# Scores of a chunked linear attention from four 32-row tiles of the array, with PSUM laid out anew

## The chip, the cores and the metric

One Trainium2 chip, a kernel on its 8 cores in one launch. Every core runs the same program: cores 2b and 2b+1 compute the layers of batch entry b alike, and share its last part by halves of the tokens. The time is the device time of the slowest core in microseconds (us). All data are f32.

## The reference, cut to what matters

Batch 4, 512 tokens, 128 features. A pooled-key attention block and a sign-weight layer come first, then four layers of causal linear attention with a GELU MLP, then a mixture of eight experts. The change touches the scores of the linear attention (16 heads of 8 features):

```python
q = elu(x @ Wq + bq) + 1;  k = elu(x @ Wk + bk) + 1;  v = x @ Wv + bv      # (B, nC, CHUNK, H, D)
KV = einsum('bnchd,bnche->bnhde', k, v);  KVcum = cumsum(KV, 1) - KV
inter = einsum('bnchd,bnhde->bnche', q, KVcum)
scores = where(tril, einsum('bnchd,bnkhd->bnhck', q, k), 0)
intra = einsum('bnhck,bnkhe->bnche', scores, v)
out = (inter + intra) / (den_inter + den_intra + eps)
x = ln(x + out @ Wo + bo);  x = ln(x + gelu(x @ W1 + b1) @ W2 + b2)
```

The kernel uses chunks of 32 tokens in place of 128, which gives the same sums.

## The kernel before

The program is written by hand, engine by engine: one block of code for PE, ACT, DVE, GpSimd (POOL) and SP each, and semaphores between them. Each engine works off its own queue in the order in which the code is written; nothing is scheduled by a tool. All weights are loaded at the start.

The four layers run as `UNITS = 8` units u: layer `u // 2`, token group `u % 2` of 256 tokens (T). Features lie on the partitions (four heads of 8 features fill 32 of them), tokens on the free axis. The unit loop of each engine is skewed: in turn u it does the attention of unit u and the layer norm and MLP of unit u-1. A turn of 2 to 7 runs so, in PE's order: key, value and query projections (L396, L407, L401), five matmuls of the identity that only keep the array busy (L332), keys to tokens (L321), norm 1 of u-1 to features (L492), states k-v (L423), up-projection of u-1 (L503), first half of the scores (L435), denominators (L443), down-projection of u-1 (L513), second half of the scores, the attention over the states before the chunk (L464), the reciprocals of the denominators to features (L451), the attention within the chunk (L474), norm 2 of u-1 to features (L522), output projection (L483). In turn 1 the key and query projections and the first half of the scores stand earlier (before L492).

Scores. A chunk n has 32 tokens. `keys_g` holds the features of the chunk's 32 keys four times, each copy masked to one head of every four (three copies by DVE, L1011, one by GpSimd, L1300). `queries_j` holds the queries spread by blocks: partitions 32j to 32j+31 have data in the columns of j only, and zeros elsewhere. Four activations on ACT (L780, `spread_queries`) write it in each unit. One full 128x128 matmul per chunk then gives scores [4 heads x 32 keys, 4 j x 32 queries] into `s_ps`, one bank for each four chunks. DVE multiplies each half by the causal mask into `probs` (L1037, `mask_scores`), the first behind `spread_last_values`, the second behind the residual sum and the statistics of the down-projection's result (L1073, `residual_sum2`).

ACT's queue in a turn: xT (L801, of the turn before), exp of keys and queries (L755, L759), value blocks (L774), keys to tokens (L768), x1T (L763), query spread (L780, four), a table load for GELU (L825), four GELUs (L785, two on each wait), a table load back (L829), inv_wide (L791), inv_T (L797). GpSimd takes the power for the layer norms (L1343), the residuals and half of the values' spread.

PSUM has eight banks of 512 columns. Before, q is in bank 0, k in 1, v, kv, the denominators and invT in 2, scores in 3 and 4, o and wo in 5, the MLP in 6 and 7. The end of the kernel (final norms, the choice of tokens for the experts, the experts) is not touched.

## Time and profile before

| | us |
|---|---|
| time, median of 3 runs | 200.43 (198.65 to 200.52) |
| span of the profiled execution, slowest core | 197.2 |
| cores' spans | 194.2 to 197.2 |
| PE, matmuls: busy | 167.9 (85%) |
| PE, weight loads: busy | 148.1 (75%) |
| DVE: busy | 152.0 (77%) |
| ACT: busy | 110.1 (56%) |
| GpSimd: busy | 92.2 (47%) |
| from one xT (L801) to the next, turns 2 to 6, starts at 72.82, 87.75, 102.57, 117.51, 132.32 | 14.93, 14.82, 14.94, 14.81 |
| share of PE, ACT, DVE in the chain that ended last | 40%, 25%, 24% |
| the scores' matmul records (128) | 17.9, 285 ns each |
| the query spread on ACT (32) | 13.1, 410 ns each |

The span runs from the first to the last instruction; the time holds what lies around it too, 3.2 us here. Busy times overlap between engines. A matmul record is one pass of an f32 matmul, which has two, each with a weight load of its own; its start is the moment of issue, and records overlap (a record of 275 ns can be followed by the next one after 111), so the busy time of a line says less than the distance between the starts. A number in brackets, as [0.53 <-ACT hidden L785], is the idle time of the engine ahead of the instruction and what ended it. The first 28 us are the first block, 28 to 148 us the eight turns, and the rest the last MLP, the final norms, the tokens' choice and the experts.

### The profile page before, as it was taken

What the parts mean: (1) busy time and instruction counts of PE and PEld (TensorE: products, weight loads), DVE (VectorE), ACT (ScalarE), POOL (GpSimd) and SP (SyncE); (2) the same over time, 40 slices, a digit from 0 to 9 for tenths busy, and PEclk for the clock granted to TensorE, in tenths of its full rate; (3) what the DMA queues carried; (4) which work ended last, traced back from release to release, by engine and by line L of the source; (5) the groups of instructions that cost most, each with busy time, mean ns of one, the idle gap of its engine ahead of it and who ended that gap; (6) DMA issues with size and microseconds to landing.
All of it is one profiled execution on the core that took longest, in us unless ns stands there. A gap on an engine that the chain in (4) does not pass through costs nothing.

```text
span 197.2 us, 5427 instructions; the slowest of 8 cores (194.2 to 197.2 us)
## 1 busy us (share of the span) xinstructions
PE 167.9 (85%) x2142; PEld 148.1 (75%) x2142; DVE 152.0 (77%) x474; ACT 110.1 (56%) x229; POOL 92.2 (47%) x205
## 2 busy tenths in 40 slices
PE   6464389698998898898898898898899999999992
PEld 6242257587986886886886886886888899999891
DVE  2587837977779969969969969969979473899962
ACT  3363246337928928928938937937923446543240
POOL 7981401814866546546546546746616434100032
PEclk9998557979999999999999999999999999999968
DMA  3998999900000000000000000000000000000000
GB/s 79 249 265 248 299 277 338 261 9 0 3 3 0 0 5 3 0 3 0 3 3 0 0 3 5 3 3 0 3 3 0 3 2 0 3 0 0 3 0 27
DMA packets 7849, 10.40 MB, mean 53 GB/s; under 512 B 1168, under 2 KB 4624, under 8 KB 7696
## 3 DMA queue, kind: packets, MB, share of 16 engines
q1 hardware_dynamic: 7824, 10.06, 17.8%
q8 instruction: 17, 0.28, 0.6%
q14 instruction: 8, 0.07, 0.1%
HBM read 9.93 MB, written 0.13 MB: 51 GB/s over the span
## 4 chain that ended last, share of the span: by engine, by line
PE 40%; ACT 25%; DVE 24%; issue 3%; POOL 3%; DMA 2%; SPq 1%; POOLq 0%; DVEq 0%
PE bank L513 8%; ACT v_blk L774 6%; ACT queries_j L780 6%; PE bank L435 5%; PE bank L464 4%; ACT L825 4%; DVE q_exp L1189 4%; DVE top_half L1186 3%; PE bank L396 3%; PE bank L474 3%; ACT hidden L785 3%; DVE bn L883 2%; DMA x_in<-in_x 2%; PE bank L332 2%; POOL rs L1343 2%
## 5 line engine op out<-in xcount | busy, mean ns | idle before, releaser
L332 PE MATMUL bank<-ident 128*128 128x128 f32 x172 | 26.7, 300 | 1.5 <-POOL ident L1254 1.5
L332 PEld LDWEIGHTS bank<-ident 128*128 128x128 f32 x172 | 24.5, 211 | 2.6 <-POOL ident L1254 1.5
L1341 POOL TENSOR_TENSOR lv<-mv,ln_eps 128x2 f32<-128x2 f32 x20 | 4.0, 198 | 36.4 <-DVE mv L886 36.4
L288 POOL COPY values_g<-v_tm 32x64 f32<-32x64 f32 x64 | 17.2, 268 | 5.1 <-POOL qk_sum L1318 1.7
L513 PE MATMUL bank<-w,hidden 128*128 128x128 f32 x128 | 16.6, 281 | 3.3 <-ACT hidden L785 3.3
L435 PE MATMUL bank<-queries_j,keys_g 128*128 128x128 f32 x128 | 17.9, 285 | 0.7 <-ACT xT L723 0.6
L513 PEld LDWEIGHTS bank<-w,hidden 128*128 128x128 f32 x128 | 15.0, 192 | 4.3 <-ACT hidden L785 4.3
L562 PE MATMUL bank<-we,hidden 128*128 128x128 f32 x128 | 18.1, 290 | 0.0
L435 PEld LDWEIGHTS bank<-queries_j,keys_g 128*128 128x128 f32 x128 | 16.5, 198 | 1.6 <-issue 1.1
L862 ACT ACTIVATE hidden<-bank 128x512 f32<-128x512 f32 x16 | 9.5, 597 | 14.0 <-PE bank L555 14.0
L555 PE MATMUL bank<-ownT,we 128*128 128x128 f32 x128 | 16.7, 276 | 0.0
L562 PEld LDWEIGHTS bank<-we,hidden 128*128 128x128 f32 x128 | 16.6, 204 | 0.0
L288 DVE COPY values_g<-v_tm 32x64 f32<-32x64 f32 x64 | 14.5, 227 | 2.0
L503 PE MATMUL bank<-x1T,w 128*128 128x256 f32 x64 | 15.9, 392 | 0.0
L555 PEld LDWEIGHTS bank<-ownT,we 128*128 128x128 f32 x128 | 15.4, 192 | 0.0
L1343 POOL TENSOR_TENSOR rs<-lv,minus_half 128x2 f32<-128x2 f32 x20 | 14.1, 703 | 1.6
L1011 DVE TENSOR_SCALAR keys_g<-kT,same_g 128x256 f32<-128x256 f32 x24 | 14.0, 638 | 0.0
L780 ACT ACTIVATE queries_j<-qT 32x256 f32<-32x256 f32 x32 | 13.1, 410 | 1.5 <-DVE qT L999 0.9
L503 PEld LDWEIGHTS bank<-x1T,w 128*128 128x128 f32 x64 | 11.5, 189 | 3.0 <-ACT x1T L763 1.5
L774 ACT ACTIVATE v_blk<-v_tm 32x256 f32<-32x256 f32 x32 | 13.1, 410 | 0.6
L785 ACT ACTIVATE hidden<-bank,cols_l 128x256 f32<-128x256 f32 x32 | 12.7, 474 | 0.1
L891 DVE TENSOR_SCALAR z<-y,mv,rs 128x128 f32<-128x128 f32 x28 | 8.4, 342 | 4.2 <-POOL rs L1343 4.2
(196 smaller groups left out, 381.7 us busy)
## 6 DMA issues: line engine op xcount, KB each, us to landing
we<-in_we SPq DMA_DIRECT2D x1, 2048.0 KB, 9.2
rows_l<-in_rows_l SPq DMA_DIRECT2D x1, 1792.0 KB, 14.3
w<-in_w SPq DMA_DIRECT2D x1, 1024.0 KB, 15.8
w_qkv<-in_w_qkv SPq DMA_DIRECT2D x1, 768.0 KB, 8.4
x_in<-in_x SPq DMA_DIRECT2D x2, 128.0 KB, 3.6
w<-in_w SPq DMA_DIRECT2D x1, 256.0 KB, 4.6
w_o<-in_w_o SPq DMA_DIRECT2D x1, 256.0 KB, 13.8
rows<-in_rows SPq DMA_DIRECT2D x1, 192.0 KB, 12.1
```

Source lines behind the costliest of these rows:

```text
L288: return eng.tensor_copy(dst[:, :, r, :, g, :], src[:, :, :, g, :])
L332: pe.matmul(banks[bank][:, 0:128], ident[:, :], ident[:, :], start=True, stop=True)
L435: mm = pe.matmul(s_ps[i][:, k * 128:(k + 1) * 128], keys_g[:, u % 2, n, :, :], queries_j[:, u % 2, n, :, :], start=True, stop=True)
L503: mm = pe.matmul(h_ps[f], w_1[:, layer(u), f * 128:(f + 1) * 128], x1T[:, u % 2], start=True, stop=True)
L513: mm = pe.matmul(y2_ps[:, t * 128:(t + 1) * 128], hidden[:, u % 2, f, t * 128:(t + 1) * 128], w_2[:, layer(u), f, :], start=(f == 0 and t ...
L555: mm = pe.matmul(u_ps[i % 3][:, f * 128:(f + 1) * 128], we_1[:, e, f * 128:(f + 1) * 128], ownT[:, g, :], start=True, stop=True)
L562: mm = pe.matmul(y_ps(i), h_e[:, i % 4, f * 128:(f + 1) * 128], we_2[:, i % E, f, :], start=(f == 0), stop=(f == NF - 1))
L774: act.activation(v_blk[q, u % 2, :, r, :], v_tm[q, u % 2], ACT.Copy).then_inc(s_vb, 1)
L780: act.activation(queries_j[q, u % 2, :, j, :], qT[q, u % 2].rearrange("p (n c) -> p n c", c=C), ACT.Copy).then_inc(s_qj, 1)
L785: act.activation(hidden[:, u % 2, f], h_ps[f], ACT.Gelu, bias=cols_l[:, layer(u), 6 + f:7 + f])\
L1011: dve.tensor_scalar(keys_g[:, u % 2, :, g, :], kT[:, u % 2].rearrange("p (n c) -> p n c", c=C), same_g[:, g:g + 1], None, ALU.mult).then_i ...
L1343: pool.tensor_tensor(rs, lv, minus_half[:, :], ALU.pow).then_inc(s_rs, 1)
```

## The change

`queries_j`, its four activations per unit, its two memsets and its semaphore go. The scores of a chunk are now four matmuls, one for each j: the 32 rows q = 32j to 32j+31 of `keys_g` (128 columns) are the weights, the same 32 rows of `qT` (32 columns) are streamed, and each j writes into a bank of its own, `s_ps[:, j]`, the upper halves of banks 0 to 3. So a unit has 32 score matmuls of 32x128 by 32 instead of 8 of 128x128 by 128. All of them stand in one call behind the up-projection and ahead of denominators and down-projection, in turn 1 too. `probs` is laid out [j, token] and each mask covers 128 tokens of all four j. The wait for the masks moves from within the attention (L474) to ahead of `spread_denominators`, as invT is now in bank 3 beside scores. In unit 0 the key projection of unit 1 waits for the denominators (`s_den`), whose bank it shares. The other matmuls' operands are as before; only their banks change.

```diff
-        s_ps = [banks[3], banks[4]]
-        o_ps, wo_ps = banks[5][:, 0:T], banks[5][:, T:2 * T]
+        bank = ctx.enter_context(nc.psum_tensor("bank", [128, 8, 512], f32))
+        banks = [bank[:, i] for i in range(8)]
+        q_ps, wo_ps, z2T_ps, invT_ps = (banks[i][:, 0:T] for i in range(4))
+        s_ps = bank[:, 0:4, T:2 * T]
+        k_ps = kT_ps = banks[4][:, 0:T]
+        kv_ps, den_ps = banks[4][:, T:2 * T], banks[4][:, T:T + NT * HEADS]
+        v_ps, o_ps = banks[5][:, 0:T], banks[5][:, T:2 * T]
...
-            def scores(u, i):
+            def scores(u):
                 pe.wait_ge(s_kg, 3 * (u + 1))
                 pe.wait_ge(s_kp, u + 1)
-                pe.wait_ge(s_qj, 4 * (u + 1))
+                pe.wait_ge(s_q, u + 1)
                 if u == 0:
                     pe.wait_ge(s_xT, G)
-                for k in range(4):
-                    n = 4 * i + k
-                    mm = pe.matmul(s_ps[i][:, k * 128:(k + 1) * 128], keys_g[:, u % 2, n, :, :],
-                                   queries_j[:, u % 2, n, :, :], start=True, stop=True)
+                for n in range(NC):
+                    for j in range(4):
+                        q = slice(32 * j, 32 * j + 32)
+                        mm = pe.matmul(s_ps[:, j, n * C:(n + 1) * C], keys_g[q, u % 2, n, :, :],
+                                       qT[q, u % 2, n * C:(n + 1) * C], start=True, stop=True)
                 mm.then_inc(pe_s, 1)
...
             def spread_denominators(u):
                 pe.wait_ge(s_iw, u + 1)
+                pe.wait_ge(s_p, 2 * (u + 1))
...
                 for n in range(NC):
-                    pe.wait_ge(s_p, 2 * u + n // 4 + 1)
...
                 if u == 1:
                     keep_clock(8)
-                    scores(u, 0)
...
                 if u < UNITS:
-                    if u != 1:
-                        scores(u, 0)
+                    scores(u)
                     denominators(u)
...
                 if u < UNITS:
-                    scores(u, 1)
                     if u == 0:
+                        pe.wait_ge(s_den, 1)
                         project_keys(1)
...
             def mask_scores(u, i):
-                dve.wait_ge(pe_s, 2 * u + i + 1)
-                dve.tensor_tensor(probs[:, u % 2, 4 * i:4 * i + 4, :],
-                                  s_ps[i][:, :].rearrange("p (t d) -> p t d", d=128),
-                                  causal[:, :, :], ALU.mult).then_inc(s_p, 1)
+                dve.wait_ge(pe_s, u + 1)
+                cols = slice(i * T // 2, (i + 1) * T // 2)
+                dve.tensor_tensor(probs[:, u % 2, :, cols], s_ps[:, :, cols], causal[:, :, :], ALU.mult)\
+                    .then_inc(s_p, 1)
```

**PE, turn 2, from the up-projection on.** A row is line, operation, output <- moving operand, weights, size, and the semaphores that it waits for; `xN` counts equal ones. Before:

```order
L503 MATMUL bank7<-x1T,w_1 128x256
L435 MATMUL bank3<-queries_j,keys_g 128x128 [waits s_qj,s_kp,s_kg]
L435 MATMUL bank3<-queries_j,keys_g 128x128 x3
L443 MATMUL bank2<-of_head,qk_sum 128x16 [waits s_kv,s_qk]
L443 MATMUL bank2<-of_head,qk_sum 128x16
L513 MATMUL bank6<-w_2,hidden 128x128 [waits s_h]
L513 MATMUL bank6<-w_2,hidden 128x128 x3
L513 MATMUL bank6<-w_2,hidden 128x128 [waits s_h]
L513 MATMUL bank6<-w_2,hidden 128x128 x3
L435 MATMUL bank4<-queries_j,keys_g 128x128 [waits s_qj,s_kp,s_kg]
L435 MATMUL bank4<-queries_j,keys_g 128x128 x3
L464 MATMUL bank5<-qT,state 32x32 [waits s_y1,s_st]
```

After (the up-projection is L500 here, the scores L432, the denominators L440, the down-projection L510):

```order
L500 MATMUL bank<-x1T,w_1 128x256
L432 MATMUL bank<-qT,keys_g 128x32 [waits s_q,s_kp,s_kg]
L432 MATMUL bank<-qT,keys_g 128x32 x31
L440 MATMUL bank<-of_head,qk_sum 128x16 [waits s_kv,s_qk]
L440 MATMUL bank<-of_head,qk_sum 128x16
L510 MATMUL bank<-w_2,hidden 128x128 [waits s_h]
L510 MATMUL bank<-w_2,hidden 128x128 x3
L510 MATMUL bank<-w_2,hidden 128x128 [waits s_h]
L510 MATMUL bank<-w_2,hidden 128x128 x3
L462 MATMUL bank<-qT,state 32x32 [waits s_y1,s_st]
L462 MATMUL bank<-qT,state 32x32 x27
L449 MATMUL bank<-ident,inv_wide 128x128 [waits s_p,s_iw]
```

All scores stand ahead of the down-projection, their waits for the spread queries are gone, and the transposes of the reciprocals (L451 before, L449 after) also wait for the masks.

**ACT, turn 2, from exp of the queries on.** Before:

```order
L759 ACTIVATE q_exp<-bank0,cols_l 128x256 [waits pe_q]
L774 ACTIVATE v_blk<-v_tm 32x2x128 [waits s_v]
L774 ACTIVATE v_blk<-v_tm 32x2x128 x3
L768 ACTIVATE keys_tm<-bank1 128x256 [waits pe_kT]
L763 ACTIVATE x1T<-bank7,cols_l 128x256 [waits pe_z1T]
L780 ACTIVATE queries_j<-qT 32x8x32 [waits s_q] x4
L825 ACT_TABLE_LOAD
L785 ACTIVATE hidden<-bank6,cols_l 128x256 [waits pe_h] x2
L785 ACTIVATE hidden<-bank7,cols_l 128x256 [waits pe_h] x2
L829 ACT_TABLE_LOAD
```

After:

```order
L754 ACTIVATE q_exp<-bank,cols_l 128x256 [waits pe_q]
L769 ACTIVATE v_blk<-v_tm 32x2x128 [waits s_v]
L769 ACTIVATE v_blk<-v_tm 32x2x128 x3
L763 ACTIVATE keys_tm<-bank 128x256 [waits pe_kT]
L758 ACTIVATE x1T<-bank,cols_l 128x256 [waits pe_z1T]
L807 ACT_TABLE_LOAD
L773 ACTIVATE hidden<-bank,cols_l 128x256 [waits pe_h] x4
L811 ACT_TABLE_LOAD
```

The table load follows directly on x1T.

**PE, unit 0, from the denominators on.** Before:

```order
L443 MATMUL bank2<-of_head,qk_sum 128x16 [waits s_kv,s_qk]
L443 MATMUL bank2<-of_head,qk_sum 128x16
L435 MATMUL bank4<-queries_j,keys_g 128x128 [waits s_qj,s_xT,s_kp,s_kg]
L435 MATMUL bank4<-queries_j,keys_g 128x128 x3
L396 MATMUL bank1<-xT,w_qkv 128x256 [waits s_ktm,s_xT]
L464 MATMUL bank5<-qT,state 32x32 [waits s_st]
L464 MATMUL bank5<-qT,state 32x32 x27
L451 MATMUL bank2<-ident,inv_wide 128x128 [waits s_iw]
```

After:

```order
L440 MATMUL bank<-of_head,qk_sum 128x16 [waits s_kv,s_qk]
L440 MATMUL bank<-of_head,qk_sum 128x16
L392 MATMUL bank<-xT,w_qkv 128x256 [waits s_ktm,s_xT,s_den]
L462 MATMUL bank<-qT,state 32x32 [waits s_st]
L462 MATMUL bank<-qT,state 32x32 x27
L449 MATMUL bank<-ident,inv_wide 128x128 [waits s_p,s_iw]
L449 MATMUL bank<-ident,inv_wide 128x128
```

The second half of the scores is gone from this place, and the key projection of unit 1 (L396 before, L392 after) has a third wait.

## Rows read from the trace of the kernel before

**Rows 1.** The head of the page.

```profile
span 197.2 us, 5427 instructions; the slowest of 8 cores (194.2 to 197.2 us)
```

**Rows 2.** The chain in order of time, unit 4: start us, us, what.

```profile
96.89 2.05 PE bank L513 x16
98.94 0.89 PE bank L435 x8
```

**Rows 3.** ACT's timeline, unit 4: start us, us, instruction, count [idle before it].

```profile
92.97 1.71 ACT L780 ACTIVATE queries_j<-qT 32x256 f32<-32x256 f32 x4
94.70 1.28 ACT L825 ACT_TABLE_LOAD   x1
96.00 1.57 ACT L785 ACTIVATE hidden<-bank,cols_l 128x256 f32<-128x256 f32 x4
...
102.57 0.56 ACT L801 ACTIVATE xT<-bank,cols_l 128x256 f32<-128x256 f32 x1 [0.95 <-PE bank L522]
```

**Rows 4.** PE's timeline, unit 4: matmul records, two for each f32 matmul.

```profile
94.95 1.05 PE L435 MATMUL bank<-queries_j,keys_g 128*128 128x128 f32 x8
95.84 0.52 PE L443 MATMUL bank<-of_head,qk_sum 128*128 128x16 f32 x4
96.89 2.05 PE L513 MATMUL bank<-w,hidden 128*128 128x128 f32 x16 [0.53 <-ACT hidden L785]
...
100.76 0.44 PE L451 MATMUL bank<-ident,inv_wide 128*128 128x128 f32 x2
```

**Rows 5.** DVE's timeline, unit 4.

```profile
98.98 0.42 DVE L1073 TENSOR_TENSOR y<-bank,res 128x256 f32<-128x256 f32 x1 [0.19 <-PE bank L513]
...
100.06 0.66 DVE L1037 TENSOR_TENSOR probs<-bank,causal 128x512 f32<-128x512 f32 x1
```

**Rows 6.** Timeline of all engines, unit 3.

```profile
84.05 0.42 DVE L1073 TENSOR_TENSOR y<-bank,res 128x256 f32<-128x256 f32 x1
...
85.12 0.66 DVE L1037 TENSOR_TENSOR probs<-bank,causal 128x512 f32<-128x512 f32 x1
...
85.95 0.44 PE L451 MATMUL bank<-ident,inv_wide 128*128 128x128 f32 x2
```

**Rows 7.** PE's timeline, weight loads (PEld) too; last, L474 by line: busy, mean ns.

```profile
99.34 0.50 PE L435 MATMUL bank<-queries_j,keys_g 128*128 128x128 f32 x3
...
101.50 0.40 PE L474 MATMUL bank<-probs,values_g 128*32 128x32 f32 x24
101.82 0.38 PE L332 MATMUL bank<-ident 128*128 128x128 f32 x1
...
94.80 1.02 PEld L435 LDWEIGHTS bank<-queries_j,keys_g 128*128 128x128 f32 x8
...
99.76 0.96 PEld L464 LDWEIGHTS bank<-qT,state 32*32 32x32 f32 x56
...
187.34 0.96 PEld L581 LDWEIGHTS bank<-ffn,kT 32*128 32x128 f32 x8 [0.41 <-DVE kT L1210]
...
L474 PE MATMUL bank<-probs,values_g 128*32 128x32 f32 x512 | 6.1, 199 | 0.0
```

**Rows 8.** Timeline of all engines, unit 1.

```profile
45.34 1.73 ACT L780 ACTIVATE queries_j<-qT 32x256 f32<-32x256 f32 x4 [0.88 <-DVE qT L999]
...
52.13 2.03 PE L513 MATMUL bank<-w,hidden 128*128 128x128 f32 x16
...
54.79 0.36 DVE L1073 TENSOR_TENSOR y<-bank,res 128x256 f32<-128x256 f32 x1
...
58.01 0.56 ACT L801 ACTIVATE xT<-bank,cols_l 128x256 f32<-128x256 f32 x1 [1.05 <-PE bank L522]
```

**Rows 9.** Timeline, unit 0; then a stretch's busy us by engine, granted clock, DMA, GB/s.

```profile
40.19 1.06 PE L396 MATMUL bank<-xT,w_qkv 128*128 128x256 f32 x2
40.54 0.18 DVE L1048 TENSOR_SCALAR den<-bank 128x32 f32<-128x32 f32 x1
...
38.70:42.10 3.40, 3.40 (x66) 2.75 (x65) 2.97 (x8) 0.78 (x2) 0.93 (x2) 0.50 0.12 34
```

More of the change, by code:

```diff
@@ L184, in build @@
         acc, result = y_b[:, 0], y_b[:, 1]
-        banks = [pb(f"bank{i}") for i in range(8)]
-        q_ps = banks[0][:, 0:T]
-        k_ps = kT_ps = banks[1][:, 0:T]
-        v_ps, kv_ps, den_ps = banks[2][:, 0:T], banks[2][:, T:2 * T], banks[2][:, 0:NT * HEADS]
-        invT_ps = v_ps
-        s_ps = [banks[3], banks[4]]
-        o_ps, wo_ps = banks[5][:, 0:T], banks[5][:, T:2 * T]
+        bank = ctx.enter_context(nc.psum_tensor("bank", [128, 8, 512], f32))
[5 more added lines that the diff above has]
+        v_ps, o_ps = banks[5][:, 0:T], banks[5][:, T:2 * T]
         h_ps = [banks[6 + f // 2][:, f % 2 * T:(f % 2 + 1) * T] for f in range(NF)]
-        y2_ps, z1T_ps, z2T_ps = h_ps[0], h_ps[2], h_ps[1]
+        y2_ps, z1T_ps = h_ps[0], h_ps[2]
         def y_ps(i):
@@ L325, in part0, with keep_clock @@
             def part0(g, k):
-                return banks[4 * g + k % 4][:, 0:T]
-            def keep_clock(n, bank=4):
+                return banks[4 * (1 - g) + k % 4][:, 0:T]
+            def keep_clock(n, bank=2):
                 for _ in range(n):
@@ L808, in _ @@
                     exp_queries(u)
-                if u == 1:
-                    for j in range(4):
-                        spread_queries(u, j)
                 if u < UNITS:
@@ L818, in _ @@
                     norm1_to_features(u - 1)
-                if u < UNITS and u != 1:
-                    for j in range(4):
-                        spread_queries(u, j)
                 if u == 0:
```

45 lines of the change are left out of this document (18 added, 27 removed).

## The prediction

> **What bounds the kernel now.** I read the page's head first, to have the execution against which the sum is made: its span is 197.2 us [rows 1], and the three timed runs have a median of 200.43 us. So 3.2 us lie around the span, and the sum below is a number of us to be added to both. The page's chain is shared out over PE, ACT and DVE, so no single engine is the bound and I had to look at one turn of the unit loop. The turns of units 2 to 7 look alike; from one xT to the next they take 14.81 to 14.94 us, as the table of the profile says. I take the turn of unit 4 (88.3 to 103.1 us) for all even ones and that of unit 3 for the odd ones.
>
> In the chain in order of time [rows 2] the down-projection's 16 records stand at 96.89, 2.05 us, and the second half of the scores right behind it, 0.89 us. What released 96.89 is in the ACT timeline [rows 3]: the four query spreads (92.97, 1.71 us with their overlap, 1.73 to the next start) stand ahead of the table load (94.70) and of the GELUs (96.00 to 97.57). The PE timeline [rows 4] shows the other side of it: the first scores from 94.95, the denominators from 95.84, and then PE idle for 0.53 us until the GELUs are there. So the ACT queue is what ends the wait ahead of the down-projection, and the change takes 1.7 us out of exactly this queue. That much speaks for it.
>
> Now what comes next. DVE [rows 5] takes up the down-projection's sum (L1073) at 98.98 after an idle time of only 0.19 us. In the odd turn [rows 6] the same instruction starts at 84.05 with no idle time at all, so DVE was busy with its own queue up to then. From L1073 on the turn is a fixed sequence: statistics, second mask (100.06), GpSimd's power, z2, transposes, xT at 102.57 [rows 3]. **So whatever ACT gives back, a turn can gain at most 0.19 us in even units and nothing in odd ones by an earlier down-projection**, but it loses in full whatever makes the down-projection later. The whole question is when PE gets to it.
>
> **The change part by part.**
>
> *ACT.* Of each of units 0 to 7 four activations of 0.41 us go. In units 2 to 7 the table load and the GELUs start about 1.7 us earlier (what stands ahead of them in the queue has not moved). The second GELU would end at 96.00 + 0.85 - 1.7, about 95.2 us: the down-projection no longer waits for ACT.
>
> *The scores' price on PE.* Before, a unit has 8 matmuls of 128x128 by 128, 16 records. Its first eight records take from 94.95 to 95.84 [rows 4], 0.11 us each, and both halves 16 x 0.112 = 1.79 us. After, there are 32 matmuls, 64 records, each loading 32 rows by 128 columns and streaming 32 columns. The one place where the kernel loads such a 32x128 piece is L581 [rows 7]: eight loads in 0.96 us, where eight of L435 take 1.02, though the matmul behind each streams 8 columns only. So it is the load that sets the 0.11 us. A load costs by its columns, and fewer rows don't make it shorter. What no row shows is four row tiles in flight with all 128 columns. The nearest row is L464, four 32x32 tiles on the diagonal: 56 loads in 0.96 us, 0.017 us each, 0.07 us per four. With 32 of 128 columns one such load should take at least a quarter of 0.11, 0.03 us, so the four overlap. Upper bound: no overlap, 64 x 0.112 = 7.2 us. Lower bound: four loads cost what four of L464 cost, 16 x 0.07 = 1.1 us. I take full overlap of the four with each load at its own 0.112 us: 16 x 0.112 = 1.79 us, the same as before. It is between the ends, and it is what both rows give together (overlap from L464, length from L581).
>
> The Trainium skill (TensorE: Matmul & The Clock Gate, LDWEIGHTS (loading the stationary operand)) speaks against a gain here: a load takes its columns divided by 1.2 GHz, and 32x128 takes as long as 128x128. By that rule, as an estimate, 16 loads of 0.107 us make 1.7 us; the trace agrees, with 0.11 us between the loads of L581 and of L435 alike.
>
> *The switch of tile shape.* PE's rows around two changes of shape [rows 7]: the last of three full matmuls of L435 begins at 99.34 + 2 x 0.11 = 99.56, and the first load of L464 at 99.76, 0.20 us later, where the next load of one shape is by then already in place. Back from the tiles, the last record of L474 (0.20 us long on the mean) begins at about 101.50 + 0.40 - 0.20 = 101.70 and the next load at 101.82: 0.12 us. The scores now stand between full matmuls (up-projection ahead, denominators behind), so each turn gets one switch in and one out more: 0.32 us.
>
> *The order.* All 64 records stand ahead of the down-projection, where before only 8 did. PE, if not held up, would have come to the down-projection at 95.84 + 4 x 0.112 = 96.29 us. It really begins to multiply at 96.89 + 0.11 = 97.00 (its first load was not ahead of time), so there were 0.71 us of slack. The second half (8 x 0.112 = 0.89) and the switches (0.32) come on top: 1.21 - 0.71 = **0.50 us later** in each even turn. The scores' other waits don't bind: the last masked keys are finished by DVE and GpSimd before 94.95, where L435 starts today without a wait.
>
> *Behind the down-projection* the 0.89 us of the second half are gone from PE, but the transposes of the reciprocals (L451, at 100.76 [rows 4]) now wait for the second mask, which DVE ends at 100.06 + 0.66 = 100.72 today and which stands behind L1073 in its queue. So the early PE waits for DVE there, and all of this part moves with L1073. In odd turns L464 has 64 records instead of 56, and L451 begins at 85.95 where the mask ended at 85.78 [rows 6]; with PE early it can begin at the mask, which gives back 0.13: 0.37 us later in each odd turn. Even turns give 3 x 0.50, odd ones 3 x 0.37: **2.6 us**.
>
> *Unit 1* is dearer. Today its first scores run early, under the first unit's layer norm, and cost nothing. PE goes from the up-projection through the denominators into L513 at 52.13 without a wait [rows 8], and DVE takes the sum only at 54.79, when it is free. Now 1.79 + 0.32 us stand in between: L513 begins at 54.24, its sum can be taken 98.98 - 96.89 = 2.09 us later, at 56.33, 1.54 us after today's. Behind it L1073 to xT takes 58.01 - 54.79 = 3.22 us today, and 102.57 - 98.98 = 3.59 us in the turns where mask, L451 and L474 are in the way, as they will be here: 0.37 more. Together **1.9 us**.
>
> *Unit 0.* The key projection of unit 1 (L396 at 40.19, effectively 40.4) now waits for the denominators' first DVE step, 40.54 + 0.18 = 40.72 [rows 9]: 0.3 us later, under half a clock (0.50 granted from 38.7 to 42.1). Against that, ACT no longer spreads unit 1's queries (45.34 to 47.07, [rows 8]), and the value blocks behind them could start 0.4 us earlier, if that key projection had not moved. I take **+0.2 us**, from -0.4 to +0.9, since PE's idle time there may also move the stretch of half clock.
>
> *At nothing*: two memsets fewer on GpSimd, far ahead of the loop (DMA fills that time); the masks read four pieces of 128 columns instead of 512 in a row, the same count of elements; z2T, invT and the keep-clock matmuls change their bank only. The attention matmuls lose their waits for the masks, which now stand ahead of L451. If the masks were dearer by 0.1 us, that would be 0.1 a turn, since both lie on DVE.
>
> Sum: 2.6 + 1.9 + 0.2 = **4.7 us**: span 201.9, time 205.1 us.
>
> **The rivals.**
> 1. *The four loads don't overlap well.* For it: only tiles that differ in their columns too (L464) are shown to overlap; the high and the low pass of one matmul stand one behind the other in each row tile. With two at a time the scores take 32 x 0.112 = 3.6 us, 1.8 more in eight units, more under the half clock: about 220 us. One at a time, 7.2 us: 5.4 more, about 250 us. Against it: the 56 loads of L464, whose four tiles differ in their rows as well, and which overlap.
> 2. *Not slower.* The 32x128 loads go at the price of L464's, 0.07 us per four: 1.1 us for the scores. Then PE reaches the down-projection 0.7 us sooner than forecast, 0.2 ahead of today; DVE gives back 0.19 in even turns, L451 0.13 in odd ones, together -1.0, and unit 1 costs 1.54 - 0.7 and 0.37, 1.2: +0.2 in all, with unit 0's 0.2 about 200.8 us. It decides below scores of about 1.3 us, where 0.50 us a turn are gone. Against it: L581's spacing. In the Trainium skill (TensorE: Matmul & The Clock Gate, Measured speedup vs the span model) four row tiles ran 3.07 times as fast as one after the other, at 512 columns; if the whole 1.79 us shrank so, to an estimated 0.6 us, this rival would hold too, and DVE's queue would still cap the gain at about this.
> 3. *The switches are hidden* (the load is taken ahead after all, as between full matmuls): 7 x 0.32 = 2.2 us less, 202.9 us. I count it to the forecast, as its low end.
>
> **How the numbers follow.** Forecast with its own range (202.5 to 208.5): 0.68. Rival 2: 0.15. Rival 1: 0.13, most of it at 220. The rest, 0.04, is a real gain by something that I don't see. The range of 199.8 to 209.0 takes in the forecast and rival 2 (0.83) and leaves rival 1 out. About 1% (2 us) is what a measurement here tells from no change. Faster by over 1% needs more than DVE's idle time can give: 0.04. Within 1% (198.4 to 202.4): rival 2 and the edge of the forecast, 0.17. Slower: 0.79.
>
> **What would show it.** Right: no idle time of PE ahead of the down-projection's first record in units 2 to 7, its releaser no longer ACT; the scores' 64 records in about 2 us; DVE's idle time ahead of the sum up from 0.19 to about 0.7 us; the turn at 15.3 to 15.4 instead of 14.9; L451 released by the mask. Wrong: scores' records in under 1.3 us or over 2.5 us; a wait of the down-projection for ACT that remains; a turn of 14.8 or less. A longer second mask or a longer stretch of half clock around 40 us would make the sum wrong in a smaller term.

## The result and the profile after

The changed kernel takes 207.04 us (median of 4 runs, 206.72 to 207.51), the kernel before 200.48 (198.65 to 200.68, 4 runs): ratio 1.0359, 95% interval 1.0313 to 1.0405. It is slower, by 6.6 us where 4.7 were forecast (205.1).

First the page of the kernel after, its head and the scores' lines (busy us, mean ns | idle before):

```profile
span 205.8 us, 6160 instructions; the slowest of 8 cores (200.5 to 205.8 us)
...
PE 174.0 (85%) x2526; PEld 151.6 (74%) x2526; DVE 152.7 (74%) x474; ACT 98.1 (48%) x197; POOL 90.3 (44%) x203
...
PE 48%; DVE 28%; ACT 11%; issue 4%; DMA 3%; POOL 3%; SPq 1%; POOLq 0%; DVEq 0%; ACTq 0%
...
L432 PE MATMUL bank<-qT,keys_g 32*128 32x32 f32 x512 | 16.4, 277 | 0.6 <-ACT xT L718 0.6
L510 PE MATMUL bank<-w,hidden 128*128 128x128 f32 x128 | 16.4, 280 | 0.2 <-ACT hidden L773 0.2
```

ACT has lost 12 us of work (110.1 to 98.1) and over half its share of the chain (25% to 11%); PE's share of it went from 40% to 48%. The down-projection (L510 now) waits for ACT 0.2 us in the whole run. The chain in order of time, one turn of core 0, against [rows 2]:

```profile
99.59 1.94 PE bank L500 x8
101.53 1.92 PE bank L432 x64
103.45 0.55 PE bank L440 x4
103.99 1.90 PE bank L510 x16
...
105.91 0.43 DVE y L1055
...
107.07 0.59 DVE probs L1020
107.66 0.14 issue
107.80 0.41 PE bank L449 x2
108.20 0.69 PE bank L471 x50
```

From x1T to the sum everything is PE now, without a gap: up-projection, all 64 score records in 1.92 us (to the start of the next line; 1.99 us to the end of the last record), denominators, down-projection. Then DVE's second mask (L1020) and behind it, 0.14 us later, the transposes of the reciprocals (L449). The timelines of the same turn, of DVE against [rows 5], and of ACT against [rows 3]:

```profile
105.91 0.42 DVE L1055 TENSOR_TENSOR y<-bank,res 128x256 f32<-128x256 f32 x1 [0.71 <-PE bank L510]
...
106.99 0.66 DVE L1020 TENSOR_TENSOR probs<-bank,causal 128x512 f32<-128x512 f32 x1
...
108.23 0.60 DVE L873 TENSOR_SCALAR z<-y,mv,rs 128x128 f32<-128x128 f32 x2 [0.58 <-POOL rs L1324]
```

```profile
99.50 1.28 ACT L807 ACT_TABLE_LOAD   x1
100.80 1.61 ACT L773 ACTIVATE hidden<-bank,cols_l 128x256 f32<-128x256 f32 x4
...
109.57 0.56 ACT L789 ACTIVATE xT<-bank,cols_l 128x256 f32<-128x256 f32 x1 [0.95 <-PE bank L519]
```

The GELUs end at 102.41, well ahead of L510 at 103.84. DVE idles 0.71 us ahead of the sum where it idled 0.19. From xT at 94.17 (the chain of the turn before) to 109.57 the turn is 15.40 us.

Unit 1, against [rows 8], and the second group, unit 0's stretch, against the last row of [rows 9] (us; busy by engine; granted clock; DMA):

```profile
57.62 2.03 PE L510 MATMUL bank<-w,hidden 128*128 128x128 f32 x16
59.69 0.42 DVE L1055 TENSOR_TENSOR y<-bank,res 128x256 f32<-128x256 f32 x1 [1.05 <-PE bank L510]
...
63.35 0.56 ACT L789 ACTIVATE xT<-bank,cols_l 128x256 f32<-128x256 f32 x1 [0.95 <-PE bank L519]
```

```profile
36.00:40.50 4.50, 2.85 (x60) 2.45 (x59) 4.28 (x14) 0.72 (x3) 3.37 (x10) 1.00 0.97 273
...
40.50:47.30 6.80, 6.52 (x153) 5.15 (x150) 4.36 (x11) 1.27 (x3) 1.61 (x3) 0.50 0.10 28
```

The granted clock is 0.50 (1.2 in place of 2.4 GHz) from 40.5 us on, 1.3 us behind the first of unit 0's narrow scores (39.18; 0.5 to 3.5 us behind it over the eight cores), until the attention of that unit is over.

All later comparisons use distances between starts that don't depend on when a core began. "Head" is from unit 0's last xT (written by ACT behind the first layers) to the xT that unit 0 gives to the next layer; "turn" is from one xT to the next, mean of five; it is split at the sum of the down-projection (y2). For the turn the core given is core 0 or 4, as in the rows.

| kernel | head, us | turn | xT to y2 | y2 to xT |
|---|---|---|---|---|
| before | 20.81 on five cores, 21.4 to 21.6 on three | 14.86 | 11.22 | 3.59, 3.71 in turn |
| after | 24.7 to 24.9 on six cores, 25.6 and 25.7 on two | 15.41 | 11.75 | 3.66 |

The slowest core's span grew by 8.6: head 21.37 to 24.69 (+3.3), five turns of +0.55 (+2.75), the part behind them 64.9 to 65.4 (+0.5), and 2.0 because unit 0 began at 38.65 on core 0 after and at 36.65 on core 4 before; over the cores these starts spread from 34.6 to 36.9 before and from 34.5 to 38.7 after, with medians of 35.9 and 36.2, so nearly all of that last piece isn't the change's.

### The profile page after: what moved, and what is told of

It reads as the page before. It is cut to its first block, busy times and chain, and to the rows that moved or that the text cites. A ratio compares the mean times of both kernels' runs of the same rounds, so it can differ in the third digit from the quotient of the medians.

```text
span 205.8 us, 6160 instructions; the slowest of 8 cores (200.5 to 205.8 us)
## 1 busy us (share of the span) xinstructions
PE 174.0 (85%) x2526; PEld 151.6 (74%) x2526; DVE 152.7 (74%) x474; ACT 98.1 (48%) x197; POOL 90.3 (44%) x203
## 4 chain that ended last, share of the span: by engine, by line
PE 48%; DVE 28%; ACT 11%; issue 4%; DMA 3%; POOL 3%; SPq 1%; POOLq 0%; DVEq 0%; ACTq 0%
PE bank L432 8%; PE bank L510 7%; PE bank L500 7%; ACT v_blk L769 5%; DVE bn L865 4%; DVE q_exp L1171 4%; DVE top_half L1168 3%; PE bank L392 3%; DMA x_in<-in_x 3%; PE bank L471 3%; PE bank L440 2%; PE bank L419 2%; PE bank L397 2%; POOL rs L1324 2%; PE bank L328 2%
## 5 line engine op out<-in xcount | busy, mean ns | idle before, releaser
L328 PE MATMUL bank<-ident 128*128 128x128 f32 x172 | 27.5, 306 | 1.5 <-POOL ident L1236 1.5
L328 PEld LDWEIGHTS bank<-ident 128*128 128x128 f32 x172 | 25.5, 218 | 2.8 <-POOL ident L1236 1.5
L432 PEld LDWEIGHTS bank<-qT,keys_g 32*128 32x128 f32 x512 | 15.5, 191 | 3.1 <-issue 3.1
L432 PE MATMUL bank<-qT,keys_g 32*128 32x32 f32 x512 | 16.4, 277 | 0.6 <-ACT xT L718 0.6
L510 PE MATMUL bank<-w,hidden 128*128 128x128 f32 x128 | 16.4, 280 | 0.2 <-ACT hidden L773 0.2
L284 DVE COPY values_g<-v_tm 32x64 f32<-32x64 f32 x64 | 14.5, 227 | 2.0
L500 PE MATMUL bank<-x1T,w 128*128 128x256 f32 x64 | 15.9, 392 | 0.0
L510 PEld LDWEIGHTS bank<-w,hidden 128*128 128x128 f32 x128 | 15.0, 192 | 0.6 <-ACT hidden L773 0.6
L500 PEld LDWEIGHTS bank<-x1T,w 128*128 128x128 f32 x64 | 11.5, 189 | 3.0 <-ACT x1T L758 1.5
L785 ACT ACTIVATE inv_T<-bank 128x256 f32<-128x256 f32 x8 | 3.1, 384 | 18.9 <-PE bank L449 18.9
## 6 DMA issues: line engine op xcount, KB each, us to landing
w<-in_w SPq DMA_DIRECT2D x1, 1024.0 KB, 15.1
```

The source lines that it names most:

```text
L284: return eng.tensor_copy(dst[:, :, r, :, g, :], src[:, :, :, g, :])
L328: pe.matmul(banks[bank][:, 0:128], ident[:, :], ident[:, :], start=True, stop=True)
L432: mm = pe.matmul(s_ps[:, j, n * C:(n + 1) * C], keys_g[q, u % 2, n, :, :], qT[q, u % 2, n * C:(n + 1) * C], start=True, stop=True)
L500: mm = pe.matmul(h_ps[f], w_1[:, layer(u), f * 128:(f + 1) * 128], x1T[:, u % 2], start=True, stop=True)
L510: mm = pe.matmul(y2_ps[:, t * 128:(t + 1) * 128], hidden[:, u % 2, f, t * 128:(t + 1) * 128], w_2[:, layer(u), f, :], start=(f == 0 and t ...
```

## The experiments

**1. Before, without the query spread.** How much can a turn gain at most from an ACT queue that is 1.7 us shorter? The four spreads are left out.

```diff
-                    for j in range(4):
-                        spread_queries(u, j)
...
-                pe.wait_ge(s_qj, 4 * (u + 1))
+                pe.wait_ge(s_q, u + 1)
```

> The kernel before without the four query spreads on ACT; the scores read the zeroed queries_j, so attention lacks its part within the chunk, in values and not in work. Theory (DVE's queue caps what ACT gives back): the turn goes from 14.86 to 14.7 to 14.8 us, PE's idle time ahead of the down-projection goes, DVE's idle time ahead of the sum L1073 goes from 0.19 to 0 in even turns; time 0.3 to 1.5 us below the kernel before. Rival (ACT is what ends each turn, and the loss comes all from the tiled scores): up to 1.6 us a turn, time 8 us or more below.

Measured: 196.57 us against 199.77, ratio 0.9848 (0.9786 to 0.9910); turns 14.37 and 14.61 in alternation, 0.39 less on the mean. The gain is twice the 0.19 us that were the forecast cap of an even turn, and four times its mean over even and odd turns: even turns give back 0.44, odd ones 0.32. Six turns make 2.3 of the 3.2 us in the time. Most of the rest is clock: in the last part of the kernel, from 186 us on, seven cores of the kernel before have two stretches of half clock, and all cores have one here (64.9 to 65.0 and 63.3 us behind the last xT). The rows of core 4, even turn, of PE and DVE:

```profile
96.09 2.03 PE L513 MATMUL bank<-w,hidden 128*128 128x128 f32 x16
...
98.72 0.36 DVE L1067 TENSOR_TENSOR y<-bank,res 128x256 f32<-128x256 f32 x1
...
99.73 0.66 DVE L1031 TENSOR_TENSOR probs<-bank,causal 128x512 f32<-128x512 f32 x1
...
99.94 0.44 PE L451 MATMUL bank<-ident,inv_wide 128*128 128x128 f32 x2
100.30 0.76 PE L474 MATMUL bank<-probs,values_g 128*32 128x32 f32 x64
```

Up to y2 the even turn gives back 0.13 (11.09), inside DVE's 0.19. The odd turn is 0.11 longer there (11.33). But y2 to xT falls to 3.28 from 3.59 and 3.71: L451 starts 0.21 us behind the start of the second mask, not behind its end, and the inner attention follows at once. So before the change it was PE's own queue that held up the stretch behind y2, by 0.3 to 0.4 us, beside the fixed sequence on DVE and GpSimd.

**2. After, with full-array scores.** Order, banks and waits are the changed kernel's; the narrow products are replaced by the eight full ones, whose queries stay zero (the two memsets that zero them are back).

```diff
-                    for j in range(4):
-                        q = slice(32 * j, 32 * j + 32)
-                        mm = pe.matmul(s_ps[:, j, n * C:(n + 1) * C], keys_g[q, u % 2, n, :, :],
-                                       qT[q, u % 2, n * C:(n + 1) * C], start=True, stop=True)
+                    at = T + n % 2 * 128
+                    mm = pe.matmul(banks[n // 2][:, at:at + 128], keys_g[:, u % 2, n, :, :],
+                                   queries_j[:, u % 2, n, :, :], start=True, stop=True)
```

> The kernel after with its order, banks and waits, but eight full 128x128 score matmuls per unit that read a zeroed queries_j (scores are zero, work is not). It has the order and not the form. Theory: the two switches of shape per turn go and the load time stays, so the turn is 0.3 to 0.45 us below after's 15.41, at 15.0 to 15.1; half-clock time in unit 0 as before, or as after if the order causes it; time 202.5 to 204. Rival (the row tiles overlap badly or the banks and mask wait cost): turn at 14.9 or below, or unchanged at 15.4.

Measured: 202.82 us, ratio 1.0156 (1.0100 to 1.0212); turn 15.08, head 22.84 on four cores and 23.96 on four. xT to y2 is 11.42, 0.20 over before: the second half of the scores ahead of the down-projection, 0.89 less 0.71 of slack by the forecast. The narrow ones add 0.33 (11.75), where 0.32 was forecast for two switches of shape. By the starts of one turn on core 0 of both runs, 0.09 us of it lies ahead of the first score, 0.13 between the first score and the denominators, and 0.09 between these and the down-projection. By the Trainium skill (TensorEngine Tiling (Array Packing), Key Properties) a change of tiling mode drains TensorE; the 0.33 us agree with that. y2 to xT is 3.66 in both, so its length has nothing to do with the scores' shape.

**3. After, with the scores split again** around the down-projection as before, still narrow. As both halves lie in the same four banks now, the second half also waits for the first mask, which it didn't do before.

```diff
                 if u < UNITS:
-                    scores(u)
+                    if u != 1:
+                        scores(u, 0)
+                    if u == 0:
+                        scores(u, 1)
                     denominators(u)
...
                 if u < UNITS:
+                    if u:
+                        scores(u, 1)
```

> The kernel after, correct, with the scores in two halves again: chunks 0 to 3 where they stood before the change, chunks 4 to 7 behind the down-projection and waiting for the first mask; four row tiles throughout. It has the form and not the order. Theory: the down-projection starts at the GELUs or earlier than before the change, so DVE waits no more for its sum, but the second half with one more pair of switches now stands ahead of the attention and makes L451 late by 0.2 to 0.5 us: turn 15.0 to 15.3, unit 1 cheaper by 1 us or more; time 203.5 to 205.5. Rival (the form itself costs, wherever it stands): turn at 15.4 or above.

Measured: 204.19 us, ratio 1.0204 (1.0139 to 1.0269). xT to y2 falls to 10.97 to 11.21 in 34 of 40 turns, as it should with only 8 of 16 slots ahead and ACT's queue short, but y2 to xT varies from 3.6 to 5.5 us, and the mean turn of a core from 15.09 to 15.76. In the long ones PE stops within the inner attention, core 2:

```profile
102.88 0.60 PE L475 MATMUL bank<-probs,values_g 128*32 128x32 f32 x45
...
103.95 0.38 PE L475 MATMUL bank<-probs,values_g 128*32 128x32 f32 x19 [0.48 <-issue]
```

That is a wait for nothing that the profile shows. What it is stays open. Of the saving of 1 us or more in unit 1 little came (head 24.2 to 24.6 for 24.7 and more): stretches of half clock at about 57 to 60 us appear on seven cores.

**4. After, all products from one row tile**, rows 0 to 31: can the loads overlap when they don't go to different tiles?

```diff
-                        q = slice(32 * j, 32 * j + 32)
+                        q = slice(0, 32)
```

> The changed kernel with the four products of a chunk all read from rows 0 to 31, so that no two of them stand in different row tiles (the scores are not the reference's). Theory: what makes 64 narrow products cost only 1.9 us is that the four row tiles work side by side. From one row tile each of the 64 takes the 0.112 us of a narrow product with its load, 7.2 us in place of 1.9, the turn is 20.4 to 20.9, the time 245 to 255. Rival: the rows don't matter (loads are short whatever tile they go to): scores stay at 1.9 to 2.5 us and the turn at 15.4 to 16.

Measured: 297.1 us (one run), turn 26.6 to 27.1. A turn of core 0, timeline, then the same stretch's busy times and clock:

```profile
140.75 11.66 PE L432 MATMUL bank<-qT,keys_g 32*128 32x32 f32 x64
```

```profile
140.75:152.35 11.60, 11.60 (x66) 11.53 (x65) 2.29 (x9) 2.23 (x4) 1.68 (x7) 0.61 0.00 1
```

Over all turns the starts lie 0.112 us apart where the clock is full (207 intervals on core 0) and 0.213 at half clock (289 intervals). The price of one record was right to the last digit; the time was over 40 us above the expectation, because the clock falls in each turn while these products run.

**5. After, the loops exchanged**: eight products of one row tile in a row, then the next tile. The work is the same.

```diff
-                for n in range(NC):
-                    for j in range(4):
+                for j in range(4):
+                    for n in range(NC):
```

> The changed kernel with the two loops of the scores exchanged: eight products in a row come from one row tile, then eight from the next, in place of four tiles in turn. Nothing else changes, the result neither. Theory: loads and products overlap only with those of another row tile; within one each product takes 0.112 us at full clock, as with all of them in one tile, so the scores take 6.5 to 7.2 us at full clock and more where the clock falls: turn 20 to 27, time 240 to 297. Rival: loads are prefetched within a tile as well: scores 2 to 3 us, turn 15.4 to 16.5.

Measured: 275.6 us (one run), turn 23.6 to 24.5. One turn of core 0:

```profile
108.13 6.80 PE L432 MATMUL bank<-qT,keys_g 32*128 32x32 f32 x64
```

6.80 us (granted clock 0.88) in place of 1.99 for the same 64 records in another order; over the turns of this core it is 6.5 to 10.0 us, the longer the lower the clock. Four tiles in turn is what makes the narrow form cheap at all.

**6. After, a quarter of the columns**: each product loads 32x32 in place of 32x128. (Eight identity products at the start now write the scores' banks, which the scores fill only in part.) The rows are core 4's.

```diff
-                        mm = pe.matmul(s_ps[:, j, n * C:(n + 1) * C], keys_g[q, u % 2, n, :, :],
+                        mm = pe.matmul(s_ps[0:32, j, n * C:(n + 1) * C], keys_g[q, u % 2, n, 0, :],
```

> The kernel after with each score matmul loading one of the four key copies only, 32 rows by 32 columns, into 32 partitions; three quarters of the scores are left out, the count of records stays 64. Theory (a load costs by its columns, four tiles overlap): four loads take 0.03 to 0.04 us instead of 0.11, the scores 0.5 to 0.7 us instead of 1.8, and the turn goes to DVE's cap of 14.65 to 14.8 us; time 201 to 203. Rival (the price lies in the count of records or in the switches): scores at 1 us or more; by L464's spacing they would take 1.1 us and the turn 14.7 to 14.9.

```profile
81.61 0.75 PE L434 MATMUL bank<-qT,keys_g 32*32 32x32 f32 x64
...
87.33 0.41 PE L451 MATMUL bank<-ident,inv_wide 128*128 128x128 f32 x2 [1.42 <-DVE probs L1022]
```

Measured: 202.98 us, ratio 1.0159 (1.0109 to 1.0209). The 64 records take 0.75 us, so columns set the price, with rows and count unchanged. Turns at full clock were 14.55 to 14.80; others longer, since half-clock stretches came up behind 85 us (mean turn 14.9 to 15.1). With PE 1.2 us earlier still, L451 waits 1.42 us for the second mask, and y2 to xT is 3.60 us at full clock (3.66 in the changed kernel): behind y2 next to nothing is won by an earlier PE as long as that wait is there.

**7. After, unit 0's scores alone on the full array**; the others stay narrow.

```diff
                 for n in range(NC):
+                    if u == 0:
+                        at = T + n % 2 * 128
+                        mm = pe.matmul(banks[n // 2][:, at:at + 128], keys_g[:, u % 2, n, :, :],
+                                       queries_j[:, u % 2, n, :, :], start=True, stop=True)
+                        continue
```

> The changed kernel with the scores of unit 0 alone done by eight products on the full array (from a block of queries that is held at zero, so unit 0's scores are zero); all other units keep the narrow ones. Theory: unit 0 loses 1.5 us because its narrow scores are followed by a stretch of half clock on every core. Without them the stretch is at most 3.4 us long or absent, as in the run with all scores on the full array, and from the first score to unit 0's last features of the next layer (24.16 us and more in the changed kernel) it takes 22.5 to 23.6 us; the turn stays 15.4, the time is 205.0 to 206.3. Rival: the stretch comes from the order (all scores ahead, the wait for both masks) and not from their width: 24.1 us or more, time 206.7 to 207.4.

Measured: 205.72 us, ratio 1.0298 (1.0243 to 1.0354). The half-clock stretch in unit 0 is gone on seven of eight cores; core 0 over the same 6.8 us from the first scores on:

```profile
34.50:41.30 6.80, 5.56 (x146) 4.86 (x147) 5.35 (x17) 1.23 (x3) 2.68 (x7) 1.00 1.03 300
```

The head is 23.17 on those seven. Unit 0 is the same program here as in experiment 2, where four cores had the stretch and four not, so with full-array scores it comes and goes (in the kernel before it is three of eight); with narrow ones and the rest as it was (the changed kernel, experiments 3, 6 and 9) all eight cores have it each time. The narrow scores of unit 0 cost 1.5 to 1.7 us of head on six cores of the changed kernel, and 2.4 or more on the two whose stretch is longer. The full-array scores of experiments 2 and 7 read zeros, and no run has them in the new order with real queries. In the old order the zeros made no clear difference: three of eight cores with real queries, two of eight with zeros (experiment 1).

The same cores show what the new order costs in unit 0 without a stretch. The key projection of unit 1 (L393 here) waits for the denominators' first DVE step, which it did not before. Core 0 of this run, then core 0 of the kernel before:

```profile
38.12 0.70 PE L393 MATMUL bank<-xT,w_qkv 128*128 128x256 f32 x2 [1.23 <-DVE den L1036]
```

```profile
39.43 0.18 DVE L1048 TENSOR_SCALAR den<-bank 128x32 f32<-128x32 f32 x1
```

Before, that projection started at 38.38, 1.23 us ahead of the end of the DVE step. From the first score it is 2.31 us to the projection before, on the five cores without a stretch, and 3.60 here.

**8. After, PE kept busy ahead of unit 0's scores** by eight full-array products of the identity. Is it the narrow scores that bring the clock down, or PE's idle time ahead of them?

```diff
                     norm_to_features(5, 0).then_inc(p_x2, 1)
-                    keep_clock(0)
+                    keep_clock(8)
```

> The changed kernel with eight products of the identity on the full array put where TensorE waits for ScalarE's features ahead of unit 0's first scores. Theory (the narrow scores themselves bring the clock down): the half-clock stretch stays, starting 1.3 to 3.5 us behind the first score, and the time is 206.7 to 207.8. Rival (what counts is the idle ahead of them): the stretch is shorter or gone on most cores and the time is 205 to 206.4.

Measured: 206.65 us, ratio 1.0348 (1.0295 to 1.0402). Both theories hold in part: on three cores the stretch is gone (head 23.6 though the scores begin 1.15 us later), on four it is 3.4 us long, on one 6.8. The time gains nothing clear over the changed kernel, since the slowest core keeps a stretch.

**9. After, the second mask ahead of the sum**, where DVE idles.

```diff
                     invert_denominators(u)
+                    mask_scores(u, 1)
                 if u:
                     residual_sum2(u - 1)
-                if u < UNITS:
-                    mask_scores(u, 1)
```

> The changed kernel with VectorE's second mask ahead of the down-projection's sum, into the 0.71 us that VectorE idles there (the scores are ready by then since the change). Theory: of the two waits that the change left unused, one is VectorE's idle ahead of the sum, while the second mask behind the statistics holds up the transposes of the denominators and all that TensorE has behind them (the chain runs mask, L449, L471, L519, xT). With the mask ahead, the chain goes over GpSimd's reciprocal root and z, whose second half ends 108.83 on core 0, 0.3 us before the z transposes start now: turn 15.0 to 15.2 in place of 15.41, time 204.8 to 206.3. Rival: the mask in front delays the sum by as much as it saves: turn 15.35 to 15.5, time 206.7 to 207.4.

```profile
103.17 0.63 DVE L1020 TENSOR_TENSOR probs<-bank,causal 128x512 f32<-128x512 f32 x1
103.82 0.42 DVE L1055 TENSOR_TENSOR y<-bank,res 128x256 f32<-128x256 f32 x1
...
106.14 0.60 DVE L873 TENSOR_SCALAR z<-y,mv,rs 128x128 f32<-128x128 f32 x2 [1.16 <-POOL rs L1323]
```

```profile
104.71 0.44 PE L449 MATMUL bank<-ident,inv_wide 128*128 128x128 f32 x2
105.08 0.76 PE L471 MATMUL bank<-probs,values_g 128*32 128x32 f32 x64
...
106.54 0.58 PE L519 MATMUL bank<-ident,z 128*128 128x128 f32 x2 [0.28 <-DVE z L873]
```

Measured: 203.17 us against 199.56, ratio 1.0173 (1.0135 to 1.0212). The mask fits into the idle time (the sum starts 0 to 0.13 us later), L449 waits for nobody, y2 to xT is 3.28 to 3.35 in place of 3.66, the turn 15.12. The turn is as expected and shows that the new wait for both masks, with the second one behind the sum, cost 0.3 us a turn. The time came out 1.6 us under the range: behind the last xT six cores take 63.9 us and two 65.3, where five took 65.4 in the changed kernel, the slowest among them. These five and these two have a stretch of half clock at 193 to 198 us, in the last part of the kernel, which the edit doesn't touch.

**10. Both edits together**, 9 and 8.

> The last kernel (the second mask ahead of the down-projection's sum) and with it the eight products of the identity in TensorE's wait ahead of unit 0's first scores, which took the half-clock stretch away on three of eight cores. Theory: both gains add: turn 15.0 to 15.2, from unit 0's last features to those of the next layer 23.6 us on some cores and 24.6 on the others (24.7 and more in the changed kernel), time 204.2 to 205.8, still slower than before. Rival: the slowest core keeps its stretch and the fill gives nothing that the time shows: the same time as without it within 0.3 us.

Measured: 203.59 us, ratio 1.0221 (1.0162 to 1.0279), no better than 9 alone. Seven cores have a head of 24.2 to 24.4 with a stretch of 3.4 us, against 24.3 to 24.4 on six with one of 6.8 us and no fill: what the clock gives back, the fill takes. The eighth core has no stretch and a head of 23.2.

**11. Before, the query spread on GpSimd.** Can the 0.39 us of experiment 1 be had? ACT's four spreads are left out.

```diff
+            def spread_queries(u):
+                pool.wait_ge(s_q, u + 1)
+                pool.wait_ge(s_kp, u + 1)
+                for j in range(4):
+                    if j:
+                        pool.wait_ge(s_qj, 4 * u + j)
+                    q = slice(32 * j, 32 * j + 32)
+                    pool.tensor_copy(queries_j[q, u % 2, :, j, :],
+                                     qT[q, u % 2].rearrange("p (n c) -> p n c", c=C)).then_inc(s_qj, 1)
+                pool.wait_ge(s_qj, 4 * (u + 1))
...
                 if u:
                     rstd1(u - 1)
-                    residual1(u - 1)
                 if u != 1:
                     spread_last_keys(u)
+                    spread_queries(u)
                 weigh_key_sums(u)
+                if u:
+                    residual1(u - 1)
```

> The kernel before, with the four copies that spread the queries taken from ScalarE and given to GpSimd, one at a time behind its share of the key spread and ahead of the key sums; the first residual goes behind these. Theory: what the spreads on ScalarE cost (0.39 us in every turn, by the run without them) comes back, since GpSimd idles 3.2 us of a turn before. A copy of 32x256 on it lies between that of 32x64 (0.26 us, 0.32 with its wait) and the 128x256 product (0.51 us), so the four take 1.3 to 2.3 us from about 92.0 on core 4 and the queries stand at 93.3 to 94.3, ahead of the first scores at 94.95. Turn 14.45 to 14.6, time 196.5 to 198. Rival: a wait for GpSimd's queries, key sums or values appears ahead of the scores, the denominators or the inner attention: turn 14.9 or more, no gain on before.

Measured: 201.91 us against 199.56, ratio 1.0105 (1.0069 to 1.0142), turn 15.07: the rival, though none of its waits. GpSimd's four copies took 2.08 us as expected. In DVE's lines (core 1, five turns; mean ns of one), before:

```profile
L1011 DVE TENSOR_SCALAR keys_g<-kT,same_g 128x256 f32<-128x256 f32 x15 | 9.9, 709 | 0.0
L288 DVE COPY values_g<-v_tm 32x64 f32<-32x64 f32 x40 | 8.5, 214 | 1.3
```

and with the spread on GpSimd, lines, then DVE's copies in the chain of one turn (start us, us), then GpSimd's timeline:

```profile
L288 DVE COPY values_g<-v_tm 32x64 f32<-32x64 f32 x40 | 13.3, 333 | 1.3
...
L1005 DVE TENSOR_SCALAR keys_g<-kT,same_g 128x256 f32<-128x256 f32 x15 | 6.6, 494 | 0.0
```

```profile
97.86 0.53 DVE values_g L288
98.42 0.65 DVE values_g L288
99.11 0.19 DVE values_g L288
99.32 0.61 DVE values_g L288
99.96 0.19 DVE values_g L288
```

```profile
97.17 1.18 POOL L1323 TENSOR_TENSOR qk_sum<-qT,k_sum 128x256 f32<-128x256 f32 x1
98.31 0.72 POOL L1328 TENSOR_TENSOR res<-z,rows_l 128x256 f32<-128x256 f32 x1
```

In the same turn GpSimd ran its key sums from 97.17 to 98.35 and its residual, two instructions, from 98.31 to 99.03 and from 99.10 to 99.87. Three of DVE's copies take 0.53, 0.65 and 0.61 in place of 0.19 us, and each ends 0.04 to 0.06 us behind the end of one of these three instructions; the copy of 0.19 at 99.11 starts between two of them, and once they are over a copy takes 0.19 again. Before, the residual stood beside the key products, which were the slow ones (709 ns, now 494). The Trainium skill (SBUF — State Buffer, Who interferes with whom) says that VectorE and GpSimd share one pair of ports, that copies and scalar products can take it, and that the loser blocks for the other's whole instruction. The rows agree: DVE's time moved with GpSimd's order, 4.8 us more in the values and 3.3 less in the keys over five turns.

**12. Before, two spreads on GpSimd and two on ACT**, the residual in its old place. `spread_queries` is that of 11 with j in 2 and 3, with a semaphore of its own; ACT keeps j in 0 and 1.

```diff
                 if u:
                     rstd1(u - 1)
                     residual1(u - 1)
                 if u != 1:
                     spread_last_keys(u)
+                    spread_queries(u)
```

> The kernel before, with two of the four spreads of the queries left on ScalarE and two given to GpSimd, behind its share of the key spread and ahead of the key sums; the first residual keeps its place, so GpSimd's residual runs beside VectorE's key products as before and not beside its copies of the values (the run with all four on GpSimd lost there: VectorE's copies went from 214 to 333 ns). Theory: ScalarE gives back 0.86 us, more than the 0.39 us a turn that it holds up; GpSimd's two take 2 x 0.53 us from about 93.6 on core 4 and are done at 94.7, ahead of the first scores at 94.95; key sums and values stand 1.05 us later, still ahead of their readers (95.84 and 100.8). Turn 14.45 to 14.65, time 196.5 to 198.5: faster than both kernels. Rival: GpSimd's values, 1.05 us later, run longer beside VectorE's copies and lengthen these, or the denominators wait: turn 14.9 to 15.1, time 199.5 to 201.

```profile
L288 DVE COPY values_g<-v_tm 32x64 f32<-32x64 f32 x40 | 10.4, 259 | 1.3
```

Measured: 198.88 us against 199.84 (12 and 17 runs), ratio 0.9957 (0.9934 to 0.9979). It beats both kernels, the one before by 0.4%. Turns are 14.5 and 15.0 in alternation, 14.70 on the mean, 0.05 over the expected range, and the time is 0.4 us over its own: DVE's copies take 259 ns in place of 214, so under half of the 0.39 us arrives (0.16).

## Why the prediction came out as it did

**What held.** The wait for ACT ahead of the down-projection is gone and the scores' 64 records take 1.92 us: four tiles overlap, each load at its own price, as taken from L464 and L581. Experiments 4 and 5 show both halves of that (0.112 us per record within a tile; 1.99 us only with four tiles in turn), and experiment 6 that columns set it. The order costs 0.20 us up to y2 (forecast 0.89 - 0.71 = 0.18) and the switches 0.33 (0.32); xT to y2 grew by 0.52 (0.50). DVE idles 0.71 us ahead of the sum ("about 0.7"), L449 follows the mask. Rivals 1 (bad overlap, 220 us and more), 2 (not slower, 200.8) and 3 (hidden switches, 202.9) are out by the same rows.

**The step that failed: "a turn can gain at most 0.19 us in even units and nothing in odd ones".** The text took everything behind L1073 for a fixed sequence of DVE and GpSimd. Experiment 1 shows 0.39 us a turn, mostly behind the sum. In the kernel before, L451 waits for `inv_wide` and for no mask: at 100.76 in [rows 4] it was held by PE's own queue, and L522 behind it was late too. The second mask ended at 100.72 [rows 5]; two engines ended there within 0.04 us of each other, and the one that L451 doesn't wait for was read as the bound. This left the sum nearly whole, because the changed kernel puts L449 behind both masks, as the prediction had it, and so can't have that gain; that the sum held is no merit of that sentence. Experiment 9 gives most of the gain back (3.66 to about 3.3 us). That is where ACT's 1.7 us went: 0.39 a turn was to be had, 0.52 was added ahead of y2, and 0.3 to 0.4 stayed behind the new wait.

**A term mis-sized: the stretch behind y2.** Forecast 0 in even turns and 0.13 given back in odd ones; measured +0.07 and -0.05, since L449 starts 0.14 us behind the mask's end and not at it. With 0.02 from the front the turn grew by 0.55 where 0.44 was forecast on the mean, 0.7 us in six turns.

**A term mis-sized: unit 0, +0.2 (from -0.4 to +0.9).** Where no half clock interferes, the order alone makes unit 0 0.79 us longer up to its attention (6.93 in place of 6.14 us from its last xT to attT, the DVE product that ends it; experiments 2 and 7). The forecast's 0.3 us for the key projection's new wait came from core 4, where the stretch of half clock had already held that projection back; on the five cores without one it moves by 1.3 us (2.31 to 3.60 from the first score), with PE idle for 1.23. The narrow scores make the head 1.5 to 2.6 us longer on top. The forecast named the way ("may move the stretch of half clock") but took it as one that moves: it is on all eight cores, not on three, and 6.8 to 10.2 us long in place of 3.4.

**A term mis-sized the other way: unit 1, +1.9.** With the full-array scores in unit 0, the stretch from there to y2 is 1.14 us longer (12.58 for 11.44) where 1.54 was forecast, and y2 to xT 0.43 (0.37 forecast): 1.6 us. That part of the forecast delay was taken up by unit 0 being later is likely, and not shown.

Together: head +3.9 on six cores where 2.1 was forecast, turns +3.3 where 2.6 was. That is 2.5 us over the forecast on a core like these, and 1.9 by the median of the runs, which also holds cores of before that had a stretch of half clock already.

## What to carry to other kernels

Narrow matmuls in row tiles cost as little as full ones only if neighbouring products go to different tiles, and changes of shape on PE's queue cost, here 0.33 us a turn for one in and one out. When one engine gives back time, look for the second queue that ends at the same moment: a row without a wait is not yet free. Check in the code whether the instruction waits at all for the one that ended just before it. A term that is read on one core under half clock can be short by a microsecond on the others. And a moved wait (both masks ahead of the transposes) can hold what was freed. Moving work to an engine that idles is not free if its SBUF traffic falls beside another's; try it in the place where the two meet least.

## What the runs showed of the hardware that was not expected

- The granted clock fell to one half behind unit 0's narrow scores on every core of four kernels (32 of 32), behind full-array ones in the same place on 5 of 16 (experiments 2 and 7, with zero queries) and on 3 of 8 in the kernel before. In experiment 4 it fell in every turn while PE's records stood without a gap: 0.61 granted on the mean of those 11.6 us.
- Within one row tile a record of 32x128 with its load takes 0.112 us at full clock and 0.213 at half; four tiles in turn take 0.03 each.
- A copy of 32x64 on VectorE takes 0.19 us, and 0.53 to 0.65 beside GpSimd's 128x256 products and sums.
- Left open: PE's stops of about 0.5 us inside the inner attention with the split narrow scores (experiment 3), and what decides, core by core, whether the clock falls in unit 0.
